# Two chained cross-attentions: the order of rounding, stores and loads in the prologue

**Profiler page.** How to read it: one execution, slowest core, us unless ns; L and a number is a source line. 1 busy time by engine, 2 the same in 40 slices (tenths; PEclk the granted TensorE clock), 3 DMA queues, 4 the chain that set the end, 5 groups by cost and what they waited for, 6 DMA issues and landing times.

```text
span 817.4 us, 17243 instructions
## 1 busy us (share of the span) xinstructions
PE 782.5 (96%) x6392; PEld 635.2 (78%) x6392; DVE 560.0 (69%) x1531; ACT 425.0 (52%) x911; POOL 402.6 (49%) x297
## 2 busy tenths in 40 slices
PE   5989899999999999999999999999999999988896
PEld 5877787888888878787877778787887888766574
DVE  5357345757575857677858778788697797687744
ACT  5234523655546474646465465565555655555551
POOL 6421202201102040403658976887779768779763
PEclk9999989999999999999999999999999999999998
DMA  8975631847546564546443345245062342500010
GB/s 266 219 210 151 178 111 54 227 135 190 128 146 162 179 153 132 158 118 159 114 112 121 94 108 167 64 113 156 35 184 86 86 116 66 139 1 16 21 34 16
DMA packets 103027, 100.67 MB, mean 123 GB/s; under 512 B 10264, under 2 KB 102176, under 8 KB 102944
## 3 DMA queue, kind: packets, MB, share of 16 engines
q1 hardware_dynamic: 101408, 98.26, 43.5%
q10 hardware_dynamic: 1536, 1.31, 0.5%
HBM read 61.65 MB, written 36.74 MB: 120 GB/s over the span
## 4 chain that ended last, share of the span: by engine, by line
PE 76%; DVE 7%; issue 4%; DMA 4%; POOL 4%; ACT 3%; SPq 2%; POOLq 0%; DVEq 0%; ACTq 0%
PE pB L379 22%; PE pB L495 13%; PE pB L458 8%; PE pB L481 7%; PE pB L579 5%; PE pPV L522 4%; PE pPV L517 4%; PE pPV L527 4%; PE pB L536 3%; POOL Y L1278 3%; PE pPV L513 2%; DMA KP<-k0d 2%; DVE m_sb L1041 2%; DVE m_sb L1043 1%; ACT P L842 1%
## 5 line engine op out<-in xcount | busy, mean ns | idle before, releaser
L1278 POOL TENSOR_TENSOR Y<-P,wv 128x512 f32<-128x512 f32 x120 | 156.5, 1321 | 106.8 <-ACT P L842 106.6
L1058 DVE TENSOR_TENSOR Y<-pB,Y 128x512 f32<-128x512 f32 x160 | 108.8, 686 | 70.5 <-PE pB L495 60.6
L458 PE MATMUL pB<-KP,QP 96*128 96x256 f32 x640 | 129.8, 288 | 4.4 <-DMA KP<-k0d 3.2
L458 PEld LDWEIGHTS pB<-KP,QP 96*128 96x128 f32 x640 | 106.6, 191 | 18.4 <-issue 7.4
L1255 POOL TENSOR_TENSOR klo<-xin,khi 128x256 fp32r<-128x256 f32 x18 | 13.3, 758 | 216.8 <-ACT khi L753 216.8
L1043 DVE TENSOR_REDUCE m_sb<-pB 128x2 f32<-128x504 f32 x160 | 108.0, 675 | 11.2 <-PE pB L458 9.5
L481 PE MATMUL pB<-QP,KP 100*128 100x512 f32 x320 | 109.2, 421 | 2.4 <-DMA QP<-mlo 2.0
L842 ACT ACTIVATE P<-pB 128x512 f32<-128x512 f32 x160 | 86.5, 596 | 43.7 <-PE pB L481 33.8
L842 ACT ACTIVATE P<-pB,ln 128x512 f32<-128x512 f32 x160 | 101.3, 692 | 0.0
L832 ACT ACTIVATE wv<-pB 128x512 fp32r<-128x512 f32 x120 | 66.8, 591 | 56.6 <-PE pB L481 55.3
L753 ACT ACTIVATE Vs<-pPV 128x512 f32<-128x512 f32 (+1 forms) x80 | 39.4, 493 | 101.5 <-PE pPV L517 68.2
(11 more groups left out here) (175 smaller groups left out, 1718.2 us busy)
## 6 DMA issues: line engine op xcount, KB each, us to landing
QP<-q0d SPq DMA_DIRECT2D x64, 192.0 KB, 4.1
KP<-k0d SPq DMA_DIRECT2D x64, 192.0 KB, 4.4
c_sb<-in_cT SPq DMA_DIRECT2D x16, 512.0 KB, 5.2
q0d<-qhi SPq DMA_DIRECT2D x32, 256.0 KB, 2.5
k0d<-khi SPq DMA_DIRECT2D x30, 256.0 KB, 2.5
q0d<-qlo SPq DMA_DIRECT2D x16, 256.0 KB, 2.8
k0d<-klo SPq DMA_DIRECT2D x15, 256.0 KB, 2.8
VB<-vipd SPq DMA_DIRECT2D x6, 640.0 KB, 3.9
```

The source lines that it names most:

```text
L458: made = mm(bank[:, sc * S:sc * S + S], QP[i][0:KROWS, j, a, sc * 128:sc * 128 + 128], KP[i][0:KROWS, j, :], start=True, stop=True)
L1058: tt(Y[:, p, dst, :], bank_of["gp", q, dst][:, :], Y[:, p, dst, :], MUL).then_inc(dv_y, 1)
L1278: tt(Y[:, p, ch, :], P[:, p, ch, :], PH[q % HR][ch].bitcast(F32), SUB).then_inc(po_y, 1)
```

**Old kernel.**

| | us |
|---|---|
| time before, median of 3 (816.88 to 821.27) | 816.89 |
| the profiled execution's own time | 819.18 |
| its span | 817.4 |
| TensorE matmul busy | 782.5 (96%) |
| VectorE busy | 560.0 (69%) |
| ScalarE busy | 425.0 (52%) |
| first query copy on ScalarE starts | 17.54 |
| first key store is issued (ScalarE's queue) | 20.22 |
| last projection product of unit 0 starts | 25.20 |

**Task.**

```python
# layer 0, per batch (hidden_states: 256 x 320, context: 256 x 512)
q = split_heads(hidden_states @ Wq.T)
k, v = split_heads(text @ Wk.T), split_heads(text @ Wv.T)            # tokens 0..76
k_ip, v_ip = split_heads(ip @ Wk_ip.T), split_heads(ip @ Wv_ip.T)    # tokens 77..255
out = merge(attend(q, k, v)) + merge(attend(q, k_ip, v_ip))
x = out @ Wo.T + bo + hidden_states
# layer 1: the same on x, text = tokens 0..251, ip = the last 4, image scores with
#   0.5 * <l2norm(probs_t @ text), l2norm(ip)> added, image shares times the mask
```

**Patch.** The two query copies of unit 0, and what VectorE subtracts for them, come ahead of the split of the value weights. The two key weights are split by halves, and the first product chain that reads them waits for each half. Unit 0's key stores are issued by SyncE instead of ScalarE, and SyncE orders the loads of unit 0 as queries, queries, keys, keys, queries, keys. In all units the two high planes of the third chunk go in one transfer that reads the same rows twice. FIRST takes more of unit 1's projections early, and 12 idle products run in place of 30. (The renumbered counts of the split weights, on all engines, are left out below.)

```diff
+HALVES = (slice(0, 2), slice(2, 4))
-FIRST = (9, 9, 9, 9, 9, 9, 9, 9, 9, 30)
+FIRST = (14, 14, 14, 14, 14, 5, 2, 2, 2, 30)
...
                     pe.wait_ge(lo_w["k0"], 1)
                     pe.wait_ge(lo_c, 4 * (u + 1))
-                    yield from chain(bank[:, 0:C], [(c, w) for w, c in pairs512(wk, slice(0, C), slice(0, 128))], pe_bg)
+                    for n, _ in enumerate(chain(bank[:, 0:C], [(c, w) for w, c in pairs512(wk, slice(0, C), slice(0, 128))], pe_bg)):
+                        yield
+                        if n == 5:
+                            pe.wait_ge(lo_w["k0"], 2)
...
-            repeat(30)
+            repeat(12)
...
         def store(engine, dma, u, job, part, planes, dram, signal):
-            for tile, z, lows in planes:
+            for tile, zs, lows in planes:
...
                 if part == 0:
-                    dma(dram[0][:, z].rearrange("m p s -> p m s"), tile[:, 0:2, :].bitcast(F32)).then_inc(signal, 16)
+                    for z in range(3)[zs]:
+                        dma(dram[0][:, z].rearrange("m p s -> p m s"), tile[:, 0:2, :].bitcast(F32)).then_inc(signal, 16)
                 else:
-                    dma(dram[1][0, z], tile[0:64, 2, :].bitcast(F32)).then_inc(signal, 16)
+                    n = len(range(3)[zs])
+                    dma(dram[1][0, zs].rearrange("z p s -> p z s"),
+                        tile[0:64, 2, None, :].to_broadcast([64, n, S]).bitcast(F32)).then_inc(signal, 16)
...
-            split_w(wk, sk0, (l_w["k0"], 16))
-            split_w(wki, ski0, (l_w["ki0"], 16))
+            for ks in HALVES:
+                split_w(wk, sk0[:, ks], (l_w["k0"], 16), ks)
+            for ks in HALVES:
+                split_w(wki, ski0[:, ks], (l_w["ki0"], 16), ks)
+            for job in JOBS[0][:2]:
+                projection(0, job)
             split_w(wv, sv0, (l_w["v0"], 16))
             split_w(wvi, svi0, (l_w["vi0"], 16))
-            for job in JOBS[0]:
-                if job == "V0":
-                    for part in range(2):
-                        store_keys(ac, nc.scalar.dma_start, 0, part)
+            for job in JOBS[0][2:]:
                 projection(0, job)
...
             for part in range(2):
                 store_queries(sp, dma, 0, part)
-            for m in range(KC):
-                load_queries(sp, dma, 0, m)
-                load_keys(sp, dma, 0, m)
+            for part in range(2):
+                store_keys(sp, dma, 0, part)
+            load_queries(sp, dma, 0, 0)
+            load_queries(sp, dma, 0, 1)
+            load_keys(sp, dma, 0, 0)
+            load_keys(sp, dma, 0, 1)
+            load_queries(sp, dma, 0, 2)
+            load_keys(sp, dma, 0, 2)
```

More of the change, by code:

```diff
@@ L414, in prepare @@
                     bank = take("bg", u, "Ka" if part == 0 else "Kb")
-                    pe.wait_ge(lo_w["k1" if L else "ki0"], 1)
+                    pe.wait_ge(*((lo_w["k1"], 1) if L else (lo_w["ki0"], 2)))
                     pe.wait_ge(lo_c, 4 * (u + 1))
@@ L699, in store @@
                 if part == 0:
-                    dma(dram[0][:, z].rearrange("m p s -> p m s"), tile[:, 0:2, :].bitcast(F32)).then_inc(signal, 16)
-                else:
-                    dma(dram[1][0, z], tile[0:64, 2, :].bitcast(F32)).then_inc(signal, 16)
+                    for z in range(3)[zs]:
+                        dma(dram[0][:, z].rearrange("m p s -> p m s"), tile[:, 0:2, :].bitcast(F32)).then_inc(signal, 16)
+                else:
+                    n = len(range(3)[zs])
+                    dma(dram[1][0, zs].rearrange("z p s -> p z s"),
+                        tile[0:64, 2, None, :].to_broadcast([64, n, S]).bitcast(F32)).then_inc(signal, 16)
         def store_queries(engine, dma, u, part):
-            store(engine, dma, u, "Qb" if part else "Qa", part, ((qhi, 0, 0), (qhi, 2, 0), (qlo, 1, 1)), qd[u], l_q)
+            store(engine, dma, u, "Qb" if part else "Qa", part, ((qhi, slice(0, 3, 2), 0), (qlo, slice(1, 2), 1)), qd[u], l_q)
         def store_keys(engine, dma, u, part):
             job = "KT" if lay(u) == 0 else "Kb" if part else "Ka"
-            store(engine, dma, u, job, part, ((khi, 0, 0), (khi, 1, 0), (klo, 2, 1)), kd[u], l_k)
+            store(engine, dma, u, job, part, ((khi, slice(0, 2), 0), (klo, slice(2, 3), 1)), kd[u], l_k)
         def head_rows(dram, m):
@@ L716, in load_queries @@
             i, js = u % 2, slice(4 * m, min(4 * m + 4, NP))
-            engine.wait_ge(l_q, 96 * (u + 1))
+            engine.wait_ge(l_q, 80 * (u + 1))
             engine.wait_ge(po_set, 2 + i)
@@ L725, in load_keys @@
             i, js = u % 2, slice(4 * m, min(4 * m + 4, NP))
-            engine.wait_ge(l_k, 96 * (u + 1))
+            engine.wait_ge(l_k, 80 * (u + 1))
             if u >= 2:
@@ L756, in split_x @@
                 ac.wait_ge(l_x, 32 * (u + 1))
-                ac.wait_ge(l_k, 96 * u)
+                ac.wait_ge(l_k, 80 * u)
                 if u:
@@ L779, in projection @@
                     M, cs, n = job_parts(job)
-                    ac.wait_ge(l_q, 96 * u)
+                    ac.wait_ge(l_q, 80 * u)
                     copy(qhi[0:M, cs, :], two(bank, M, n)).then_inc(ac_bg, 1)
@@ L838, in weights @@
                     ac.wait_ge(pe_pv, (q - PR) // 2 + 1)
-                    ac.wait_ge(lo_w["ki0"], 1)
+                    ac.wait_ge(lo_w["ki0"], 2)
                     ac.wait_ge(lo_w["v0"], 1)
@@ L1190, in vector_program @@
             split_c(0)
-            split_w(wk, sk0, "k0", 2)
-            split_w(wki, ski0, "ki0", 3)
+            for n, ks in enumerate(HALVES):
+                split_w(wk, sk0[:, ks], "k0", 2 + n, ks)
+            for n, ks in enumerate(HALVES):
+                split_w(wki, ski0[:, ks], "ki0", 4 + n, ks)
+            for job in JOBS[0][:2]:
+                projection(0, job)
             dv.wait_ge(po_v, 6)
@@ L1212, in vector_program @@
                             if a == [B - 1, "Qb"]:
-                                split_w(wq, sq1, "q1", 7)
+                                split_w(wq, sq1, "q1", 9)
                         elif what == "shift":
@@ L1238, in vector_program @@
                     if u == B - 3 and j == NP - 1:
-                        split_w(wki, sk1, "k1", 8)
+                        split_w(wki, sk1, "k1", 10)
             normalize(U - 1, NG - 1)
@@ L1310, in gpsimd_program @@
             po.wait_ge(po_v, 6)
-            split_w(wv, sv0, "v0", 4)
-            split_w(wvi, svi0, "vi0", 5)
+            split_w(wv, sv0, "v0", 6)
+            split_w(wvi, svi0, "vi0", 7)
             po.wait_ge(lo_w["vi0"], 1)
@@ L1334, in gpsimd_program @@
                     if u == 0 and j == 3:
-                        split_w(wo, so0, "o0", 6)
+                        split_w(wo, so0, "o0", 8)
                     if u in (B - 1, B) and j == 3:
@@ L1341, in gpsimd_program @@
                     if u == B - 3 and j == NP - 1:
-                        split_w(wvi, sv1[0], "v1", 9, slice(0, KC))
-                        split_w(wvi, sv1[1], "v1", 10, slice(KC, EC))
+                        split_w(wvi, sv1[0], "v1", 11, slice(0, KC))
+                        split_w(wvi, sv1[1], "v1", 12, slice(KC, EC))
                     if u == B + 1 and j == 1:
-                        split_w(wo, so1, "o1", 11)
+                        split_w(wo, so1, "o1", 13)
             norms(U - 1, NG - 1)
@@ L1460, in sync_program @@
                         sp.wait_ge(lo_w["o0"], 1)
-                        sp.wait_ge(lo_w["k0"], 1)
+                        sp.wait_ge(lo_w["k0"], 2)
                         sp.wait_ge(ac_set, 2)
```

**Outcome.** The edit hardly moved the run time (-0.35%).

The changed kernel took 815.24 us (median of 20 runs, 812.70 to 819.37), the kernel before 818.48 us beside it (20 runs, 813.35 to 822.13). The ratio is 0.9965, with a 95% interval from 0.995 to 0.998. Single runs of one kernel differ by 6.7 to 8.8 us, and the interval is that of the ratio of the means. The profiled execution took 814.14 us with a span of 812.2 us and a mean granted clock of 0.992; the one of before had a span of 817.4 us and 0.981. The pair of traces is therefore 5.2 us apart, more than the medians (3.2 us).

The account below looks back on a forecast made before the run. A chain of transfers (queries and keys projected, stored, read back) was taken to set the pace until the first maximum, TensorE later; 2 + 1.5 - 1.5 + 1.5 = 3.5 us off 816.9 gave 813.4 us, range 810.8 to 816.6.

Parts of the forecast that it names:

- The first maximum: Unit 0's prologue: query stores leave about 3 us sooner, first keys arrive near 31.5 us, saving 2 us.
- The new pace of unit 1's projections: Unit 1's key work moves ahead, so its stores no longer hold back the low shift rows: 1.5 us saved.
- The clock ahead of the maxima: TensorE idles about 2.5 us before the first maximum, may then run at half clock, costing about 1.5 us.
- The clock around the first final scores: Closing TensorE's wait for low shift rows removes most of a stretch at 0.67 mean granted clock: about 1.5 us saved.

Follow-up runs that it names:

- second trace: The changed kernel as it is, run again beside the kernel before on the chip of two other follow-up runs: 816.06 us, ratio 0.9948.

**Why the time came out as forecast and most of its steps did not.**

The forecast of 813.4 us held: 815.24 us, inside the range from 810.8 to 816.6 us, and a gain of 3.2 us beside the 3.5 us summed up. But that the number held is luck in part: of its four terms one held, one was too large, one was wrong and one came without the reason given for it, and the main cause was not among them.

**The main cause, missed.** The changed kernel has 18 idle products fewer, and so 18 matmuls and 18 weight loads fewer in TensorE's program (6374 of each in place of 6392). That moved a transfer of instructions out of unit 2's key load, a load that comes some 65 us after the idle products. With these instructions present, unit 2's first maximum waited 1.9 to 2.1 us for its keys (four traces, of four kernels); without them 0.7 to 0.9 us (seven traces, of five kernels). It is the instructions and not their duration: the changed kernel with 18 products of 32 columns added, over by 30.96 us and so 0.94 us ahead of the first maximum at 31.90 us, waited 2.13 us and took 1.000 of the kernel before (0.9974 to 1.0026), where the changed kernel took 0.9948 (0.9928 to 0.9967). With 30 full idle products it took 0.9991. In each of the four traces with the long wait one instruction transfer lies in that load, between 92.5 and 95 us; in the other seven it comes at 98 to 104 us, behind the load. In the four it held one DMA engine for 1.2 to 1.5 us while all were busy. The Trainium skill, page "Runtime: NRT & Kernel Launch", section "Instruction fetch mechanics", says that each engine's instruction memory is refilled in 16 KiB blocks by a DMA queue of its own, and calls the cost mostly hidden. The trace agrees on the size (51 packets of 0.84 MB in all, 16 KB each), but this one was not hidden: TensorE waited 1.2 us longer.

The wait is only a part of it. From unit 1's shift to unit 2's shift the four traces took 51.1 to 54.4 us, the seven 48.5 to 50.2 us, means of 53.2 and 49.3 us. Of the difference of 3.9 us, 1.2 us is the wait; the rest goes with TensorE's lower clock, in two of the four right behind the wait (0.67 from 95 to 100 us after a wait of 2.13 us) and in all four under the products of 32 columns that follow at about 110 us: from 120 to 130 us the granted clock was 0.75 to 0.93 in the four and 0.89 to 1.00 in the seven. Why it stays down longer in the four is not shown, and with one or two traces for each kernel it may in part be chance.

The transfer is not enough by itself, either. The kernel before with 12 idle products and nothing else changed waited 0.93 us for those keys, and took 0.9983 of its time (0.996 to 1.0005): its first maximum started only 0.6 us sooner, TensorE idled 4.18 us ahead of it, and the maxima ran partly at low clock and took 17.1 us in place of 15.7 us. By these runs the gain needs both the fewer instructions and the early rounding of the queries.

**The first maximum: mechanism right, size too large.** Step: queries rounded ahead let their stores leave 3 us sooner, which starts the first maximum 2 us sooner. The stores left at 15.07 us in place of 18.14 us, and the maximum started at 32.08 us in place of 33.38 us: 1.3 us. The loads were mis-sized: the key stores were issued by 22.93 us, as forecast, but SyncE took 3.93 us and not 2.6 us to issue the query loads behind them, so that the key loads began at 27.03 us and not at 25.6 us; from there the keys took 5.05 us and not 5.9 us. Counted from TensorE's first product, which itself varies between traces by 0.7 us, the four traces with the query copies behind the value weights took 23.7 to 24.8 us to the first maximum, 24.4 us on average, and the seven with them ahead 23.2 to 23.9 us, 23.5 us on average. So the head start is about 1 us by these means, no more than the spread between the traces of one kind. The earlier stores, the split by halves and SyncE's key stores share it, and which brings how much was not taken apart. It is needed, though: with the query copies alone put back behind the value weights the kernel took 0.9997 of the time before. There the keys came 1.1 us later, TensorE idled 4.45 us, ran at a granted clock of 0.66 from 30 to 40 us, and the maxima took 19.9 us in place of 17.2 us.

**The new pace of unit 1's projections: wrong.** Step: FIRST brings unit 1's key stores forward, which frees the low shift rows and is worth 1.5 us (these are the rows of QP that hold the low parts of a unit's maxima). The wait for the rows fell, but only from 1.78 to 1.17 us, and the maxima ended later: from first maximum to shift it took 17.2 us in place of 15.7 us, and 17.2 us as well in the kernel before with the new FIRST alone. Of that stretch VectorE, which takes the maxima, was idle for 1.5 us in place of 0.7 us, as TensorE brings the first maxima more slowly with 14 products among three of them; and it was busy for 15.7 us in place of 15.0 us, as more of its subtractions for unit 1's keys now come before the shift. In the later steps, with 5 and 2 products, TensorE then ran out of work and waited for VectorE, 2.01 us at the shift in place of 1.17 us. With FIRST alone put back the changed kernel took 0.9918 and, measured again, 0.9942 of the time before; in the kernel before, the new FIRST alone gave 1.0006. It brought nothing. The pair before and after says about 1 us lost up to the first final scores (1.6 less 0.6 us); in the traces with a low clock among the maxima that loss does not show, 24.6 and 24.5 us from first maximum to first final scores with FIRST put back against 24.5 us in the changed kernel's second trace.

**The clock ahead of the maxima: right.** Step: with 12 idle products TensorE idles about 2.5 us, may then run at half clock, and that costs 1.5 us. It idled 2.96 us in the profiled execution, where no low clock followed, and 2.73 us in a second trace, where it did: 0.83 from 30 to 40 us, and 18.6 us from first maximum to shift in place of 17.2 us, a cost of 1.4 us. The profiled execution was the lucky one: of the eight traces with 12 long idle products seven have a granted clock under 1 among the maxima (0.66 to 0.83 from 30 to 40 us), of the three with 30 none has.

**The clock around the first final scores: the gain came, the reason did not.** Step: the closed gap ahead of the first final scores removes most of a stretch at low clock behind them, which gives 1.5 us back. The gap did not close (1.17 us). Yet the stretch was gone in both traces of the changed kernel: a granted clock of 1.00 from 50 to 60 us in place of 0.84, and 1.00 in place of 0.89 from 75 to 90 us. From unit 0's shift to unit 1's they took 33.1 us, the kernel before 36.7 us. That is 3.6 us, of which 0.6 us is the shorter wait. Traces with a low clock only between 50 and 60 us took 34.3 to 34.5 us, so by these traces that stretch alone cost 1.2 to 1.4 us; those with 0.89 from 75 to 90 us as well took 36.2 to 36.7 us. The closed gap is not the cause: with FIRST put back the gap was 1.73 and 1.69 us, and the stage took 33.2 and 33.1 us. Nor is the gain in time explained by this stage: with the 18 short products added it took 33.1 us too, and the kernel was not faster than before. What keeps the clock up there stays open; with the planes in two transfers it was 0.83 from 50 to 60 us.

**Transfers of two planes at once: rightly left out.** With the planes in two transfers again the kernel took 0.9967 of the time before, like the changed one.

So the sum of 3.5 us stood for other terms than its own. Stage by stage, the two traces of the changed kernel against the one of the kernel before:

```
                                  before, us   changed, us    gained, us
start to first maximum            33.4         32.1, 31.8      1.3,  1.5
first maximum to unit 0's shift   15.7         17.2, 18.6     -1.6, -3.0
unit 0's shift to unit 1's        36.7         33.1, 33.1      3.6,  3.6
unit 1's shift to unit 2's        52.9         48.6, 48.5      4.3,  4.4
unit 2's shift to unit 15's       602.3        602.8, 603.5   -0.5, -1.3
unit 15's shift to the end        76.5         78.4, 77.1     -1.9, -0.6
span                              817.4        812.2, 812.7    5.2,  4.7
```

The largest gain is the stage with the instruction transfer, of which 1.2 us is the shorter wait itself. The medians are 3.2 us apart (3.5 us on the second chip); the traces were faster than that, and what single traces add stays open. The last stage took 74.6 to 78.5 us in all eleven traces, and no run here says why.

**What to carry to other kernels.**

Idle products on TensorE cost instructions as well as time: if a count of fillers changes, look at loads much later in the trace for an instruction transfer that now falls in or out of them. A number of fillers can be tested apart from its duration by adding as many tiny ones. When a change bundles several steps, undo each alone: here the whole gain went with either of two steps (the fewer idle products, the early rounding) and with neither of two others (the pace of unit 1's projections, the planes in one transfer), and from one pair of traces alone the clock would have had the credit.

**What the runs showed that was not expected.**

- One 16 KB instruction transfer took one of 16 DMA engines for 1.2 to 1.5 us; where it fell into a load on full queues that TensorE waited for, TensorE waited 1.2 us longer.
- Executions of the changed kernel spread from 812.7 to 819.4 us. Its three runs with a mean granted clock of 0.981 took 818.8 us on average, its four with 0.992 took 813.5 us. Two traces of the same kernel have their low stretches in different places.
- A stretch at low clock among the maxima followed also where TensorE idled only 0.94 us, behind 18 products of 32 columns (granted clock 0.83 from 30 to 40 us), and not where long products ran on until 1.05 us or less ahead of the first maximum.
